# Attention block between two feed-forward blocks: P times V per key tile in half-width bursts, maxima units of both heads, head sums moved directly

**Profile.** One profiled execution on the slowest core, in us unless ns is written; L12 is line 12 of the kernel. 1 busy time (PEld: TensorE's weight loads), 2 busy tenths in 40 slices (PEclk: granted clock), 3 DMA queues, 4 the chain that ended last, 5 costly groups with the idle time before them and its releaser, 6 DMA issues.

```text
span 856.2 us, 13427 instructions
## 1 busy us (share of the span) xinstructions
PE 769.5 (90%) x4904; PEld 234.6 (27%) x4905; DVE 766.6 (90%) x976; ACT 606.9 (71%) x1144; POOL 183.1 (21%) x379
## 2 busy tenths in 40 slices
PE   5876669999999999989999998999999989988953
PEld 2653441222222222212222221222222212222542
DVE  6889988899999999999999999899999989964583
ACT  2114580688888888868888887788888868877310
POOL 3545221111111112212111112211112212122220
PEclk9998985799999999989999999899999989999977
DMA  4000000000000001000000100000002000000110
GB/s 105 1 1 1 0 1 1 0 13 15 13 19 20 14 13 63 14 13 15 14 14 13 62 26 14 3 24 14 13 14 64 13 13 14 13 14 13 62 37 13
DMA packets 18654, 16.91 MB, mean 20 GB/s; under 512 B 8096, under 2 KB 11808, under 8 KB 18592
## 3 DMA queue, kind: packets, MB, share of 16 engines
q1 hardware_dynamic: 12144, 15.31, 5.3%
q10 hardware_dynamic: 2352, 0.66, 0.4%
q0 software_dynamic: 4096, 0.13, 0.3%
HBM read 6.43 MB, written 9.44 MB: 19 GB/s over the span
## 4 chain that ended last, share of the span: by engine, by line
PE 56%; DVE 19%; issue 10%; ACT 9%; POOL 3%; DVEq 1%; DMA 1%; POOLq 0%; SPq 0%; ACTq 0%
PE ps L1050 23%; PE ps L1039 21%; DVE mh L711 11%; PE ps L1023 8%; ACT ring L860 7%; ACT outT L867 2%; DVE terms L733 2%; PE ps L904 1%; DMA X<-in_L_attn_x_dram 1%; DVE ring L661 1%; PE ps L893 1%; POOL XB L349 1%; DVE X L671 1%; DVE terms L666 1%; DVE top L719 1%
## 5 line engine op out<-in xcount | busy, mean ns | idle before, releaser
L711 DVE TENSOR_REDUCE mh<-ps 128x1 f32<-128x1024 f32 x512 | 601.7, 1216 | 24.6 <-PE ps L1023 19.2
L860 ACT ACTIVATE ring<-ps 128x512 f32<-128x512 f32 x1024 | 532.7, 604 | 121.9 <-PE ps L1039 121.7
L1023 PE MATMUL ps<-KT,QT 48*128 48x512 bf16 x1024 | 349.3, 398 | 11.4 <-DVE mh L711 9.0
L1039 PE MATMUL ps<-QT,KT 51*128 51x512 bf16 x1024 | 314.6, 388 | 10.8 <-ACT ring L860 7.2
L1050 PE MATMUL ps<-ring,Vx 128*32 128x512 f32 x2048 | 278.0, 615 | 2.4
L1039 PEld LDWEIGHTS ps<-QT,KT 51*128 51x128 bf16 x1024 | 76.2, 94 | 328.6 <-ACT ring L860 267.0
L416 POOL TENSOR_TENSOR mp<-zeros,top 128x8 bf16<-128x8 f32 x32 | 6.3, 198 | 486.2 <-DVE top L719 486.2
L1023 PEld LDWEIGHTS ps<-KT,QT 48*128 48x128 bf16 x1024 | 75.1, 94 | 107.9 <-DVE mh L711 98.6
L428 POOL DMA_DIRECT2D QT<-mrow x128 | 69.8, 551 | 40.6 <-DVE mrow L728 40.6
L1050 PEld LDWEIGHTS ps<-ring,Vx 128*32 128x32 f32 x2048 | 40.6, 108 | 67.1 <-issue 54.2
L801 ACT ACTIVATE ring<-ps 128x512 f32<-128x512 f32 x32 | 17.3, 601 | 52.0 <-DVE ring L550 23.6
(11 more groups left out here) (108 smaller groups left out, 365.7 us busy)
## 6 DMA issues: line engine op xcount, KB each, us to landing
head_sums<-outT SPq DMA_DIRECT2D x32, 256.0 KB, 2.0
terms<-head_sums SPq DMA_DIRECT2D x32, 128.0 KB
QT<-mrow SPq DMA_DIRECT2D x128, 0.8 KB
QT<-mrow POOLq DMA_DIRECT2D x128, 0.8 KB, 1.6
out_dram<-X SPq DMA_DIRECT2D x4, 256.0 KB, 2.3
wfc_n<-in_L_ffn_W_fc_dram SPq DMA_DIRECT2D x1, 256.0 KB, 3.2
wpj_n<-in_L_ffn_W_proj_dram SPq DMA_DIRECT2D x1, 256.0 KB, 3.6
rope<-rope_tables ACTq DMA_DIRECT2D x1, 128.0 KB, 6.1
```

The source lines that it names most:

```text
L711: v.tensor_reduce(mh[:, n // A_STEP % 2, at:at + 1], ps[:, bank:bank + 2, :].rearrange("p a b -> p (a b)"), AX.X, ALU.max).then_inc(a_free, 1)
L860: a.activation(ring[:, n % PRING, :], ps[:, EXP[n % C_EXP], :], ACT.Exp, scale=SCALE).then_inc(p_ready, 1)
L1023: mm = t.matmul(ps[:, A0 + 2 * (n % 2) + x, :], QT[rows, j, at:at + P], KT[rows, j, (2 * half + x) * 512:(2 * half + x + 1) * 512], start= ...
L1039: t.matmul(ps[:, EXP[n % C_EXP], :], KT[rows, j, kt * P:(kt + 1) * P], QT[rows, j, c * CS:(c + 1) * CS], start=True, stop=True).then_inc(b ...
```

**Starting point.**

- Time, median of 3 runs: 863.67 us (863.22 to 864.12)
- The profiled execution: 857.98 us, span 856.2 us
- TensorE busy: 769.5 us (90%)
- VectorE busy: 766.6 us (90%)
- ScalarE busy: 606.9 us (71%)
- GpSimd busy: 183.1 us (21%)
- Row maxima, VectorE, 512 units: 601.7 us, idle before them 24.6 us
- Exponentials, ScalarE, 1024 tiles: 532.7 us, idle before them 121.9 us
- Scores for maxima / for exponentials / P times V, TensorE: 349.3 / 314.6 / 278.0 us
- Window 260 to 340 us (inside the loop), busy: TensorE 78.68, VectorE 78.31, ScalarE 70.33 of 80 us
- Chain that ended last, by engine: TensorE 56%, VectorE 19%, no visible wait 10%, ScalarE 9%

**Computes.**

```python
x = x + 0.5 * ffn(layernorm(x))     # 128 -> 512 -> gelu -> layernorm -> 128, ternary weights
x = x + attention(layernorm(x))     # 16 heads of 8 columns, rope, softmax over 2048 keys
x = x + 0.5 * ffn(layernorm(x))
# attention, per head:
#   scores = (q @ k.T) / sqrt(8); p = softmax(scores); out = p @ v
# then out @ wo.T + bo
```

**Modification.**

- P times V: one key tile of both heads at a time. Each of the four groups of 32 output partitions takes one head and one half (256 columns) of the queries, so a burst is four matmuls of 256 columns, and there are two bursts where there was one; it runs two key tiles behind the exponentials. Every head's sum is then complete in its rows, and the bank and its copy are 256 columns wide.
- Scores: the exponentials' tiles alternate between the heads; a unit of the maxima holds 512 keys of both heads (one bank each) and its reduction gives two numbers. The last reduction is over four parts instead of two.
- Head sums: after every group eight DMAs (four issued by SyncE, four by GpSimd), each of 8 partitions by 256 columns, write them straight to their place on chip; the tensor in HBM and the additions are gone. The place has two copies, by chunk.
- The last chunk: VectorE takes the reciprocals earlier, right behind the first chunk's squares, and does that multiplication itself; the output projection of this chunk, its normalization and its transposition come earlier in the orders of TensorE and VectorE, between the steps of chunks 0 to 2.

```diff
-A_STEP = 2 * CT * 2
+A_STEP = CT * NC
-BATCH = 4
+QH = CS // 2
+PV_LAG = 2
-REC_AT = 8
-OUT_AT = 4
+REC_AT = 6
+OUT_AT = 2
...
+        def sum_rows(h, kind, half, g):
+            j, c = g % PAIRS, g // PAIRS
+            r, to = 64 * h + 32 * half + HD * kind, 64 * h + HD * j
+            return (OD[to:to + HD, c % 2, kind, half * QH:(half + 1) * QH], outT[r:r + HD, g % 2, :])
...
-                sp.dma_start(sums[g], outT[:, g % 2, :]).then_inc(o_out[g % 2], 16)
-                            sp.dma_start(OD[HR * h:HR * (h + 1), 2 * kind + par, :],
-                                         sums[c * PAIRS:(c + 1) * PAIRS, r:r + HD, :]).then_inc(od_in, 16)
+                for kind in range(2):
+                    for half in range(2):
+                        to, at = sum_rows(0, kind, half, g)
+                        sp.dma_start(to, at).then_inc(o_out[0][g % 2], 16)
...
-            def add_sums(c):
-                pool.wait_ge(od_in, 16 * OD_DMAS * (c + 1))
-                g.tensor_tensor(OD[:, 2, :], OD[:, 2, :], OD[:, 3, :], ALU.add).then_inc(od_sum, 1)
-                g.tensor_tensor(OD[:, 0, :], OD[:, 0, :], OD[:, 1, :], ALU.add).then_inc(od_sum, 1)
+            def sums(i):
+                pool.wait_ge(po_free, i + C_ONE + 1)
...
+                        g.dma_start(to, at).then_inc(o_out[1][i % 2], 16)
...
             def row_max(n):
                 u = n % A_STEP
-                h, q, half_ = u % 2, u // 2 % CT, u // (2 * CT)
+                q, kb = u % CT, u // CT
+                bank = A0 + 2 * (n % 2)
                 dve.wait_ge(a_ready, n + 1)
-                v.tensor_reduce(mh[:, n // A_STEP % 2, at:at + 1],
-                                ps[:, bank:bank + 2, :].rearrange("p a b -> p (a b)"), AX.X, ALU.max).then_inc(a_free, 1)
+                v.tensor_reduce(mh[:, n // A_STEP % 2, :, q, kb], ps[:, bank:bank + 2, :], AX.X, ALU.max)\
+                    .then_inc(a_free, 1)
...
             squares(1, 0)
-            chunk_and_next(1, 0, 0)
             reciprocals(NC - 1)
-            chunk_and_next(1, 1, 1)
+            v.tensor_tensor(OT[:, (NC - 1) * CS:NC * CS], OD[:, (NC - 1) % 2, 0, :], OD[:, (NC - 1) % 2, 1, :],
+                            ALU.mult).then_inc(ot_ready, 1)
+            square(1, 1, 0)
+            variance(1, 0, 0)
+            square(1, 1, 1)
+            add_square(1)
             output_chunk(NC - 1)
...
-            a.copy(outT[:, g % 2, :], ps[:, PO, :]).then_inc(po_free, 1)
+            a.copy(outT[:, g % 2, :], ps[:, PO, 0:QH]).then_inc(po_free, 1)
...
             def max_mm(m):
-                h, q, half = u % 2, u // 2 % CT, u // (2 * CT)
+                h, q, kb = 1 - x, u % CT, u // CT
...
             def exp_mm(g, k):
-                b, r4 = k // BATCH, k % BATCH
-                h, kt = r4 // 2, 2 * b + r4 % 2
+                kt, h = k // 2, k % 2
...
-                for r4 in range(BATCH):
-                    h, kt = r4 // 2, 2 * b + r4 % 2
-                    mm = t.matmul(ps[32 * r4:32 * r4 + 32, PO, :], Vx[:, kt, col:col + 32],
-                                  ring[:, (b * BATCH + r4) % PRING, :], start=(b == 0), stop=(b == NB - 1))
+                for h in range(2):
+                    col = (2 * (g % PAIRS) + h) * VW
+                    for half in range(2):
+                        r = 64 * h + 32 * half
+                        mm = t.matmul(ps[r:r + 32, PO, 0:QH], Vx[:, kt, col:col + 32],
+                                      ring[:, (2 * n + h) % PRING, half * QH:(half + 1) * QH],
+                                      start=(kt == 0), stop=(kt == NT - 1))
                 mm.then_inc(pv_done, 1)
...
-                    if k % BATCH == BATCH - 1:
-                        b = n // BATCH - 1
-                        if b >= 0:
-                            pv_batch(b // NB, b % NB)
+                    if k % 2 and n // 2 >= PV_LAG:
+                        pv_tile(n // 2 - PV_LAG)
...
             both(1, 0, 0)
-            expand(1, 2)
+            late("O", NC - 1)
+            for k in range(1, KH):
+                expand_block(1, 2, k)
+            pe.wait_ge(x1_ready, 2 * NC + C_TWO)
+            expand_block(1, 2, 0)
             both(1, 1, 1)
-            late("O", NC - 1)
-            both(1, 2, 0)
             late("F", NC - 1)
+            contract(1, 2, 0)
             pe.wait_ge(taken, NC)
             expand(1, 3)
+            sum_squares(1, 2, 0)
             both(1, 3, 1)
```

More of the change, by code:

```diff
@@ L41 @@
 VCOLS = NH * VW + 32 - VW
-A_STEP = 2 * CT * 2
+A_STEP = CT * NC
 B_STEP = 2 * NT
-BATCH = 4
-NB = B_STEP // BATCH
+QH = CS // 2
+PV_LAG = 2
 LEAD = 25
@@ L53 @@
 CUT_AT = 2
-SUM_AT = 3
-REC_AT = 8
-OUT_AT = 4
+REC_AT = 6
+OUT_AT = 2
 ROW_DMAS = 4
-OD_DMAS = 8
-LATE = {(NG - 2, 5): ("O", 0), (NG - 2, 6): ("O", 1), (NG - 2, 7): ("O", 2),
-        (NG - 1, 1): ("F", 0), (NG - 1, 3): ("F", 1), (NG - 1, 5): ("F", 2)}
+OD_DMAS = 4
+LATE = {(NG - 2, 23): ("O", 0), (NG - 2, 27): ("O", 1), (NG - 2, 31): ("O", 2),
+        (NG - 1, 7): ("F", 0), (NG - 1, 15): ("F", 1), (NG - 1, 23): ("F", 2)}
 QSTEPS = 12
@@ L75 @@
 C_ONE = 1
-C_RING = PRING // BATCH
+C_RING = PRING // 2
 def rope_tables():
@@ L90, in macaron @@
     rope_dram = nc.inline_tensor(rope_tables(), name="rope_tables").ap()
-    sums = nc.dram_tensor("head_sums", [NG, P, CS], F32, kind="Internal").ap()
     with ExitStack() as ctx:
@@ L169, in macaron @@
         late_rows = terms[:, :, :, :, :].rearrange("p n t h r -> p (n t h r)").bitcast(F32)
-        OD = late_rows[:, 0:4 * CS].rearrange("p (s n) -> p s n", s=4)
+        OD = late_rows[:, 0:4 * CS].rearrange("p (c s n) -> p c s n", c=2, s=2)
         xl = late_rows[:, 4 * CS:8 * CS].rearrange("p (c t d) -> p c t d", c=NC, t=CT)
         Vx = sb("Vx", [P, NT, VCOLS])
-        mh = sb("mh", [P, 2, A_STEP])
+        mh = sb("mh", [P, 2, 2, CT, NC])
         top = sb("top", [P, 2 * CT])
@@ L180, in macaron @@
         mrow = sb("mrow", [P, 2, 32], BF16)
-        outT = sb("outT", [P, 2, CS])
+        outT = sb("outT", [P, 2, QH])
         wo_n = sb("wo_n", [P, D])
@@ L226, in macaron @@
         rows_ready = sem("rows_ready")
-        o_out = [sem(f"o_out{x}") for x in range(2)]
-        od_in = sem("od_in")
-        od_sum = sem("od_sum")
+        o_out = [[sem(f"o_out{h}_{x}") for x in range(2)] for h in range(2)]
         od_rec = sem("od_rec")
@@ L274, in rows, with sums @@
                         .then_inc(m_in[0][j], 16)
-            def sums_out(g):
+            def sums(g):
                 sp.wait_ge(po_free, g + C_ONE + 1)
-                sp.dma_start(sums[g], outT[:, g % 2, :]).then_inc(o_out[g % 2], 16)
[L281 to L290, removed]
-                            sp.dma_start(OD[HR * h:HR * (h + 1), 2 * kind + par, :],
-                                         sums[c * PAIRS:(c + 1) * PAIRS, r:r + HD, :]).then_inc(od_in, 16)
+                if g >= 2 * PAIRS and g % PAIRS == 0:
+                    sp.wait_ge(ot_ready, g // PAIRS - 1)
+                for kind in range(2):
+                    for half in range(2):
+                        to, at = sum_rows(0, kind, half, g)
+                        sp.dma_start(to, at).then_inc(o_out[0][g % 2], 16)
             rows(0)
@@ L296, in _ @@
                 if g:
-                    sums_out(g - 1)
+                    sums(g - 1)
                 if g + 1 < NG:
                     rows(g + 1)
[L300 to L303, removed]
+            sums(NG - 1)
             for c in range(NC):
@@ L429, in rows @@
                         .then_inc(m_in[1][j], 16)
-            def add_sums(c):
-                pool.wait_ge(od_in, 16 * OD_DMAS * (c + 1))
-                g.tensor_tensor(OD[:, 2, :], OD[:, 2, :], OD[:, 3, :], ALU.add).then_inc(od_sum, 1)
-                g.tensor_tensor(OD[:, 0, :], OD[:, 0, :], OD[:, 1, :], ALU.add).then_inc(od_sum, 1)
+            def sums(i):
+                pool.wait_ge(po_free, i + C_ONE + 1)
+                if i >= 2 * PAIRS and i % PAIRS == 0:
+                    pool.wait_ge(ot_ready, i // PAIRS - 1)
+                for kind in range(2):
+                    for half in range(2):
+                        to, at = sum_rows(1, kind, half, i)
+                        g.dma_start(to, at).then_inc(o_out[1][i % 2], 16)
             def divide(c):
-                pool.wait_ge(od_sum, 2 * (c + 1))
                 pool.wait_ge(od_rec, c + 1)
-                g.tensor_tensor(OT[:, c * CS:(c + 1) * CS], OD[:, 0, :], OD[:, 3, :], ALU.mult).then_inc(ot_ready, 1)
+                g.tensor_tensor(OT[:, c * CS:(c + 1) * CS], OD[:, c % 2, 0, :], OD[:, c % 2, 1, :], ALU.mult)\
+                    .then_inc(ot_ready, 1)
             pool.wait_ge(t_ev, C_EXP + TURNS * NC)
+            cut_max(0)
+            rows(0)
             for i in range(NG):
[L445 to L449, removed]
+                if i:
+                    sums(i - 1)
+                if i + 1 < NG:
+                    cut_max(i + 1)
+                    rows(i + 1)
```

(109 more changed lines are left out.)

**Predicted.** The prediction took the exchange over TensorE's long burst to bound the loop, with VectorE setting the pace afterwards. 864 less 15 (loop), 2 (behind the last maxima) and 8 (end) gave about 839, stated as 841 us, range 826 to 860.

**Outcome.** Change in run time: -4.9%.

The kernel after takes 821.0 us (median of 4 runs, 818.07 to 823.3) where the kernel before takes 863.89 us beside it (863.22 to 866.48): a ratio of 0.9505, 95% interval 0.9474 to 0.9537, or 42.9 us less. The kernel before was timed again beside the experiments and ran in two clusters (857.7 to 859.1 us with a mean granted TensorE clock of 0.941 to 0.945, and 863.3 to 866.9 us with 0.929 to 0.936); why it does so is open.

The account below looks back on a forecast made before the run.

Parts of the forecast that it names:

- no engine was the limit of the loop before, the exchange over the long burst was: Attention loop before: ScalarE idles 0.33 us for scores while TensorE is in a 1.00 us P-times-V burst; group about 19.3 us.
- VectorE sets the pace afterwards: Loop after: two score pairs and a shorter burst, 1.11 to 1.21 us, fit beside exponentials and one 1.11 us VectorE reduction.
- the loop's term: Attention loop: a group falls to 18.8 us, 0.5 us less, times 31 groups, about 15 us saved.
- VectorE's own floor: Attention loop: reductions about 1.11 us each behind the first, so a group of 16 with small steps needs about 18.5 us.
- 2 us saved behind the last maxima: Behind the last maxima: ScalarE's 0.33 us of idle per batch mostly goes, saving about 2 us.
- 8 us behind the loop: Behind the loop: last chunk's reciprocals move into VectorE's 4.00 us of idle, normalization starts some 12 us earlier; 8 us saved.
- the missing trip through HBM: Head sums: the HBM round trip and the additions were claimed not to be on the path in the loop.
- The feared cost of two bursts for one: P-times-V bursts: filling and draining TensorE twice, 0.25 us per four tiles, loses 64 us, near 917 us; chance of slower 0.14.

**Why the prediction was right in direction and short in size.**

**The main cause.** The kernel got faster chiefly because TensorE's P-times-V bursts became half as long, so that ScalarE's exponentials and VectorE's maxima no longer run dry behind them. A group of the attention loop (one chunk, one pair of heads) went from 19.33 to 18.41 us. With bursts of the old length put back and all else changed, it took 19.72 us; with the old order of the scores put back and the short bursts kept, one key tile later, 18.40 us. The loop's groups up to the last two give 23.4 of the 34.7 us by which the two traces differ. The rest is 8.5 us behind the loop, from the new orders of the engines, and 3.85 us ahead of it, less 1.0 us lost in the last two groups.

**Right: no engine was the limit of the loop before, the exchange over the long burst was.** With half of VectorE's maxima left out, a group of the kernel before still took 19.30 us, although VectorE had been busy 98% of the loop. The idle that named the cause was small, 0.33 us of ScalarE before every four exponentials, and it was on the path every time.

**Right: VectorE sets the pace afterwards.** The chain that ended last went from 19% to 65% VectorE, and with the maxima halved the new kernel's group fell to 17.96 us.

**Wrong: the size of the loop's term.** The step was "I take 18.8 us for a group: 0.5 us times 31 is about 15 us". VectorE's own floor had been read as about 18.5 us, and 0.3 us stood on top of it without a reason. Nothing of that kind is there: 12 reductions in a row run at 1.13 us each, and a group is 18.41 us in all ordinary groups. The saving per ordinary group is 0.92 us, 21.2 us for 23 of them. The six groups at and behind VectorE's reciprocals saved 2.2 us together, 0.4 us each: there one reciprocal holds up the maxima for 3.35 us, and in both kernels TensorE's granted clock falls behind it (at the first of them to 0.62 from 371 to 376 us before and to 0.50 from 345 to 350 us after). So the term was 23.4 us, not 15. The forecast was 841 us in a range from 826 us; the time was 821.0 us.

**Missing: what the score order does ahead of the loop.** The forecast had no term for that stage. There TensorE runs at 1.2 GHz, and two maxima scores of the same head took it 1.50 us per unit, longer than VectorE's reduction (1.23 us). With one score of each head the unit takes 1.15 us. With the old score order back, units took 1.51 us again. The two traces differ by 3.85 us at the first copy of sums, which also holds the gain of the first group. That copy came between 170.42 and 175.21 us in four traces with the same code up to there, at 177.73 us in the kernel before and at 183.65 us with the old score order; so the unit's time is shown, and the 3.85 us are not firm.

**Wrong: 2 us saved behind the last maxima.** The forecast was that ScalarE's idle goes there too. The last two groups got 1.0 us longer. In GpSimd's order the DMAs of the sums now stand ahead of the normalization of the finished chunks, and they wait for the copy of the group before: GpSimd stood idle 9.43 us with the chunk's statistics ready. TensorE, whose order is fixed, stood 3.83 us at the first transposition of these chunks and ScalarE 5.07 us for scores. With the transpositions 4 to 12 tiles later the last group took 17.13 instead of 22.77 us and the kernel 813.72 us, so the stall cost more than the forecast gain.

**Right: 8 us behind the loop.** It was 8.5 us. The last chunk's reciprocals (3.35 us) went into idle time of VectorE, as forecast, and its normalization came earlier. With the old orders but the direct sums, the stretch took 60.0 us, against 60.9 us before and 52.4 us after: the order as a whole gives it (its steps were not run one by one), not the missing trip through HBM, which the forecast had called off the path only inside the loop.

**The feared cost of two bursts for one.** The way to the slower side was a fixed cost of each burst, 0.25 us more for every four tiles with nothing hidden. Two half bursts hold TensorE 2 x 0.57 = 1.14 us where one full burst held it 1.00 us. The narrower matmuls are not the reason: the work of two half bursts back to back took 1.00 us, so it is 0.07 us for each separate burst. The Trainium skill (TensorEngine Tiling (Array Packing), Key Properties) says that a change of tiling mode drains TensorE; a fixed part in each burst agrees with that, and the 0.14 us is what this case shows of it. The cost is real and hidden: between long bursts the eight scores took 2.39 - 1.00 = 1.39 us, between short ones, with the maxima halved, 2 x (1.11 - 0.57) = 1.08 us, so 0.31 us of waiting stood against the 0.14 us. With the maxima halved TensorE's period is 1.11 us for a key tile against 1.13 us for a reduction, so by these numbers a slightly costlier switch would have made TensorE the limit.

**The base, and the miss added up.** The sum was made from one trace and set against the median. The trace of before is 5.9 us under its median and that of after 2.3 us over its own, so the traces show 34.7 us and the medians 42.9 us; these 8.2 us are in no trace and stay open. The forecast's terms came to 25 us. Of the 17.9 us above that, the loop's term gives 8.4, the base 8.2, the stage ahead of the loop 3.85 and the stretch behind it 0.5, less 3.0 for the last two groups. The loop's term is the largest part, but with it alone put right the sum would have been some 830 us, still inside the range.

**What to carry to other kernels.**

When several engines are nearly always busy (in this loop TensorE and VectorE 98% and ScalarE 88%) and one of them shows a small wait at every step, look for the longest piece of work that the engine ahead of it can't be interrupted in, and cut that piece. Here the floor to forecast by was the distance of back-to-back instructions of the next engine, without an allowance added. Before new DMA issues are given to an engine, look at what they wait for, what else is in its order behind them, and who stands waiting for that. Judge a stage by marks inside the trace (here the copies of the sums) where totals of the same code differ by more than the stage is worth.

**What was not expected of the hardware.**

TensorE's clock after a stall can cost more than the stall. In the kernel after, the granted clock was 0.52 in the window from 750 to 755 us, with the hole, 0.80 in the next 5 us and 1.00 behind that; with the old orders behind the loop it was back at 1.00 within 4 us of the end of the same hole. With the old score order a like hole (ScalarE idle 6.04 us) was followed by 0.50 (the 1.2 GHz level) from 760 to 780 us although TensorE was busy 10.00 of every 10 us there, and the last interval was 34.98 us instead of 22.77. With the long bursts it was 32.98 us, with a granted clock of 0.50 from 800 to 810 us and TensorE busy 9.47 of 10 us. Ahead of the loop, in the kernel before, it was 0.50 from 130 to 160 us with TensorE busy 10.00 of every 10 us. Why it came back in some stretches and not in others was not settled. The Trainium skill (TensorE: Matmul & The Clock Gate, Part 1) says that the throttled state is the default and that activity releases it; in these three stretches it lasted through a busy engine, and the measurement decides.

A reduction of 1024 columns costs VectorE the same with two results (1.13 us in a row) as with one (1.11 us in the kernel before); two in a row take 2.35 us in both kernels.
